# Loops over tiles replaced by code written out for every tile, in a four-layer graph network kernel

## The edit

`in_steps` no longer makes a loop: all steps of all stages are written out, in the same order, with constant addresses and wait values. `Tile` loses its loop register. All callers pass no engine and no `unrolled` any more. The steps, their lags, the buffers and the attention's programs are as before (the sorting by step and then by place in the list gives the order that the old straight code had).

```diff
 class Tile:
-    def __init__(self, loop, offset):
-        self.loop, self.offset = loop, offset
+    def __init__(self, offset):
+        self.offset = offset
...
     def times(self, size, add=0):
-
-        if isinstance(self.loop, int):
-            return self.offset * size + add
-        return self.loop * (UNROLL * size) + (self.offset * size + add)
-
-    def turn(self, size, slots=UNROLL):
-
-        whole = (self.offset // slots + 1) * size
-        return whole if isinstance(self.loop, int) else self.loop * size + whole
+        return self.offset * size + add
...
     def has(self, back):
-
-        return not isinstance(self.loop, int) or self.offset >= back
+        return self.offset >= back
...
-def in_steps(eng, n, stages, unrolled=False):
-
-
-    deepest = max(lag for lag, _ in stages)
-    first = -(-(deepest + UNROLL) // UNROLL)
-    last = n // UNROLL
-
-    def straight(steps):
-        for s in steps:
-            for lag, stage in stages:
-                if 0 <= s - lag < n:
-                    stage(Tile(0, s - lag))
-
-    if unrolled or last - first < 2:
-        straight(range(n + deepest))
-        return
-    straight(range(first * UNROLL))
-    with eng.Fori(first, last) as i:
-        for j in range(UNROLL):
-            for lag, stage in stages:
-                stage(Tile(i, j - lag))
-    straight(range(last * UNROLL, n + deepest))
+def in_steps(n, stages):
+
+
+    order = []
+    for k, (lag, _) in enumerate(stages):
+        for t in range(n):
+            when = lag(t) if callable(lag) else t + lag
+            if when is not None:
+                order.append((when, k, t))
+    for _, k, t in sorted(order):
+        stages[k][1](Tile(t))
...
-                in_steps(sp, NT, [(0, load_next), (3, load_weights), (7, store)])
+                in_steps(NT, [(0, load_next), (3, load_weights), (7, store)])
```

More of the change, by code:

```diff
@@ L71, in landed @@
     def landed(self, tile, back=0):
-        return tile.turn(16, len(self.sems)) + (self.bases[self.place(tile)] - 16 * back)
+        return self.bases[self.place(tile)] + 16 * (tile.offset // len(self.sems) + 1 - back)
     def used(self, n):
@@ L220, in stage @@
                 def stage(t):
-                    if isinstance(t.loop, int) and t.offset < DC * len(self.jobs):
+                    if t.offset < DC * len(self.jobs):
                         chunk(eng, t.offset)
@@ L353, in scatter_records @@
                         rec[:, t.offset, :], None).then_inc(scattered.sem(t), 16)
-                in_steps(pool, ET, [(0, scatter_records)], unrolled=True)
+                in_steps(ET, [(0, scatter_records)])
             @block.scalar
@@ L371, in copy_hot @@
                     nc.scalar.activation(hot_hi_t[:, t.half, :], p_hot[t.half][:], ACT.Copy).then_inc(hot_copied.sem, 1)
-                in_steps(act, ET, [(0, copy_hot)])
+                in_steps(ET, [(0, copy_hot)])
             @block.vector
@@ L474, in _ @@
                 dve.wait_ge(src_all_done, 1)
-                in_steps(dve, ET, [(0, make_table), (3, sum_rank), (2, rank)])
+                in_steps(ET, [(0, make_table), (3, sum_rank), (2, rank)])
                 dve.wait_ge(nodes_mm, 1)
@@ L532, in look @@
                                      start=True, stop=True).then_inc(looked.sem, 1)
-                in_steps(pe, ET, [(0, turn), (1, look)])
+                in_steps(ET, [(0, turn), (1, look)])
                 pe.wait_ge(last_pos_done, 1)
@@ L712, in load_weights @@
                 def load_weights(t):
-                    if isinstance(t.loop, int) and t.offset == 0:
+                    if t.offset == 0:
                         weights.load(sp)
@@ L718, in prefetch @@
                 def prefetch(t):
-                    if isinstance(t.loop, int) and t.offset == 0:
+                    if t.offset == 0:
                         load_first(sp)
                 if to_nodes:
-                    load_weights(Tile(0, 0))
+                    load_weights(Tile(0))
                 else:
-                    in_steps(sp, ET, [(0, store), (0, load_weights), (8, prefetch)])
+                    in_steps(ET, [(0, store), (0, load_weights), (8, prefetch)])
                 if to_nodes:
@@ L742, in gpsimd @@
                 if to_nodes:
-                    in_steps(pool, ET, [(4, gather_own), (0, gather), (10, scatter)], unrolled=True)
+                    in_steps(ET, [(4, gather_own), (0, gather), (10, scatter)])
                 else:
-                    in_steps(pool, ET, [(0, gather)], unrolled=True)
+                    in_steps(ET, [(0, gather)])
             def scalar(act):
@@ L763, in scalar @@
                     stages += [(6, norm("squares", act)), (6, norm("std", act)), (8, norm("apply", act))]
-                in_steps(act, ET, stages)
+                in_steps(ET, stages)
                 if late_jobs:
@@ L823, in vector @@
                 if to_nodes:
-                    in_steps(dve, ET, [(7, norm("rstd", dve)), (5, residual), (7, norm("shift", dve)),
+                    in_steps(ET, [(7, norm("rstd", dve)), (5, residual), (7, norm("shift", dve)),
                                        (2, low), (1, run_sums),
@@ L827, in vector @@
                 else:
-                    in_steps(dve, ET, [(1, run_sums), (2, low), (4, rows_out),
+                    in_steps(ET, [(1, run_sums), (2, low), (4, rows_out),
                                        (7, weights.early(weights.low_chunk, dve))])
@@ L852, in product @@
                         .then_inc(product_done.sem, 1)
-                in_steps(pe, ET, [(0, turn), (3, product)])
+                in_steps(ET, [(0, turn), (3, product)])
             def close():
@@ L931, in load @@
                         sp.wait_ge(x_plus_beta.sem, x_plus_beta.upto(t, UNROLL))
-                n = NREST if isinstance(t.loop, int) and t.offset == NT - 1 else P
+                n = NREST if t.offset == NT - 1 else P
                 sp.dma_start(xs[0:n, t.slot, :], x_dram[bass.ds(t.times(P), n), :])\
@@ L940, in load_first @@
                 for n in range(UNROLL):
-                    load(sp, Tile(0, n))
+                    load(sp, Tile(n))
             def sync(sp):
@@ L993, in gpsimd @@
                 if inner:
-                    in_steps(pool, NT, [(0, fetch), (1, add_beta)], unrolled=True)
+                    in_steps(NT, [(0, fetch), (1, add_beta)])
                 else:
-                    in_steps(pool, NT, [(0, fetch), (5, apply_twice)], unrolled=True)
+                    in_steps(NT, [(0, fetch), (5, apply_twice)])
             def scalar(act):
@@ L1012, in split_weights @@
                 def split_weights(t):
-                    if isinstance(t.loop, int) and t.offset == 0:
+                    if t.offset == 0:
                         act.wait_ge(product_done.sem, product_done.all(ET))
                     weights.early(weights.high_chunk, act)(t)
-                in_steps(act, NT, stages + [(5, split_weights)])
+                in_steps(NT, stages + [(5, split_weights)])
             def vector(dve):
@@ L1081, in vector @@
                               (0, low), (4, ratio)]
-                in_steps(dve, NT, stages + [(6, weights.early(weights.low_chunk, dve))])
+                in_steps(NT, stages + [(6, weights.early(weights.low_chunk, dve))])
             def tensor(pe):
@@ L1110, in tensor @@
                     pe.wait_ge(whole_weight_in, 16)
-                    in_steps(pe, NT, [(0, whole_product)])
+                    in_steps(NT, [(0, whole_product)])
                 else:
-                    in_steps(pe, NT, [(0, turn), (1, product)])
+                    in_steps(NT, [(0, turn), (1, product)])
             def close():
@@ L1275, in pairs_of @@
                 def pairs_of(t):
-                    return [Tile(0, n) for n in range(5 * t.offset // 2, min(5 * (t.offset + 1) // 2, ET))]
+                    return [Tile(n) for n in range(5 * t.offset // 2, min(5 * (t.offset + 1) // 2, ET))]
                 def rows_free(act, t):
@@ L1312, in defaults @@
                             if n.has(2):
-                                store_pair(Tile(0, n.offset - 2))
+                                store_pair(Tile(n.offset - 2))
                             if n.offset == ET - 1:
-                                store_pair(Tile(0, n.offset - 1))
+                                store_pair(Tile(n.offset - 1))
                                 store_pair(n)
@@ L1323, in load_nodes @@
                                      .partition_broadcast(P)).then_inc(node_row_in.sem(t), 16)
-                    in_steps(sp, ET, [(0, defaults), (4, load_nodes)], unrolled=True)
+                    in_steps(ET, [(0, defaults), (4, load_nodes)])
                     for s, v in out_scattered.used(ET):
@@ L1358, in scatter @@
                             .then_inc(out_scattered.sem(t), 16)
-                    in_steps(pool, ET, [(0, gather), (7, ev_low), (7, gather_own), (18, scatter)], unrolled=True)
```

(13 more changed lines are left out.)

## What the kernel has to compute

```python
# layer 0
msg = h[dst] @ W_neigh.T + b_neigh
neigh = segment_sum(msg, src) / maximum(deg, 1)
out = relu(h @ W_self.T + b_self + neigh)
x = layernorm(h + layernorm(h + out) * gamma + beta)
# layer 1
agg = segment_sum(x[dst], src)
x = layernorm(x + relu(x @ self_w.T + self_b + agg @ neigh_w.T + neigh_b))
# layer 2
agg = segment_sum(x[dst] * edge_weight[:, None], src)
x = layernorm(x + agg @ weight.T)
# layer 3: attention over the edges of a source, 8 heads
q, k, v = split(x @ W)
alpha = segment_softmax(sum(q[src] * k[dst]) per head, src)
x = layernorm(x + segment_sum(alpha * v[dst], src))
```

## Where the time went without the edit

| what | value |
|---|---|
| time, median of 3 runs | 1640.92 us (1640.46 to 1645.88) |
| profiled execution: its time | 1634.73 us |
| profiled execution: its span | 1632.6 us, 25640 instructions |
| PE busy | 1409.1 us (86%) |
| DVE busy | 1211.5 us (74%) |
| ACT busy | 884.7 us (54%) |
| POOL busy | 785.7 us (48%) |
| DMA moved | 333.50 MB, mean 204 GB/s |
| instruction queues | 25 packets, 0.41 MB, and 45 packets, 0.36 MB |

### Profiler output for the unedited kernel

One profiled execution on the slowest core, in us unless ns is written; L12 is line 12 of the kernel. 1 busy time (PEld: TensorE's weight loads), 2 busy tenths in 40 slices (PEclk: granted clock), 3 DMA queues, 4 the chain that ended last, 5 costly groups with the idle time before them and its releaser, 6 DMA issues. The chain is left out here.

```text
span 1632.6 us, 25640 instructions
## 1 busy us (share of the span) xinstructions
PE 1409.1 (86%) x6032; PEld 1019.2 (62%) x6032; DVE 1211.5 (74%) x3291; ACT 884.7 (54%) x1983; POOL 785.7 (48%) x765
## 2 busy tenths in 40 slices
PE   1749999999998699999999949885889999999961
PEld 1338883444443588777777737663777788888850
DVE  8969877999999788676666648775357777776773
ACT  2212216777777221287777747776345655555543
POOL 2743216666664332254554546776223445454535
PEclk9869999999999799999999979998899999999985
DMA  3037538989996555498999965654989933333312
GB/s 116 2 108 255 162 126 261 292 297 300 298 302 235 181 189 165 150 300 300 311 298 304 312 222 162 181 179 165 348 275 293 312 112 107 99 107 95 106 62 86
DMA packets 155002, 333.50 MB, mean 204 GB/s; under 512 B 21409, under 2 KB 26569, under 8 KB 154677
## 3 DMA queue, kind: packets, MB, share of 16 engines
q1 hardware_dynamic: 112212, 201.74, 35.8%
q0 software_dynamic: 42720, 130.99, 26.7%
HBM read 213.59 MB, written 123.98 MB: 207 GB/s over the span
## 5 line engine op out<-in xcount | busy, mean ns | idle before, releaser
L1105 PE MATMUL pp_n<-w_self_whole,xt 128*128 128x512 f32 x632 | 276.9, 597 | 3.6 <-DVE y_outer L1063 3.5
L1105 PEld LDWEIGHTS pp_n<-w_self_whole,xt 128*128 128x128 f32 x632 | 116.1, 190 | 163.8 <-issue 129.4
L662 PE MATMUL pp_e<-w_hi,edge_hi 128*128 128x512 f32 x480 | 199.7, 416 | 0.1
L642 POOL DMA_INDIRECT g<-neigh_rows,node_idx x158 | 153.3, 970 | 91.6 <-DMA neigh_rows<-rows 52.2
L757 ACT ACTIVATE edge_hi<-sums 128x512 fp32r<-128x512 f32 x120 | 75.3, 628 | 221.6 <-DVE sums L790 218.7
L662 PE MATMUL pp_e<-w_hi,edge_lo 128*128 128x512 f32 x480 | 189.8, 396 | 0.0
L662 PE MATMUL pp_e<-w_lo,edge_hi 128*128 128x512 f32 x480 | 188.9, 393 | 0.0
L790 DVE TENSOR_TENSOR_SCAN sums<-same_run,sums,pt_e 128x128 f32<-128x128 f32 (+1 forms) x468 | 185.6, 458 | 1.8 <-issue 0.2
L1035 DVE TENSOR_TENSOR pp_n<-pp_n,g 128x512 f32<-128x512 f32 x158 | 110.3, 698 | 61.1 <-PE pp_n L662 42.6
L1341 POOL TENSOR_TENSOR ev_lo<-ev,ev_hi 128x512 fp32r<-128x512 f32 x40 | 51.6, 1290 | 213.2 <-ACT ev_hi L1403 213.2
L842 PE MATMUL pt_e<-ident,e 128*128 128x128 f32 x480 | 78.7, 291 | 69.0 <-ACT e L750 37.4
(11 more groups left out here) (214 smaller groups left out, 3670.3 us busy)
## 6 DMA issues: line engine op xcount, KB each, us to landing
values<-done SPq DMA_DIRECT2D x234, 256.0 KB, 5.2
neigh_rows<-rows SPq DMA_DIRECT2D x80, 256.0 KB, 2.0
xt<-in_x_turned SPq DMA_DIRECT2D x79, 256.0 KB, 5.3
x<-in_x SPq DMA_DIRECT2D x78, 256.0 KB, 5.2
x<-values SPq DMA_DIRECT2D x78, 256.0 KB, 4.3
pair<-values SPq DMA_DIRECT2D x39, 512.0 KB, 5.8
out_x<-pair SPq DMA_DIRECT2D x39, 512.0 KB, 6.7
w_stage<-in_L_gnn_W SPq DMA_DIRECT2D x3, 1024.0 KB, 5.5
```

What stands on the lines that cost most here:

```text
L642: nc.gpsimd.indirect_dma_start(to[:, landed.place(t), :], None, x_dram, bass.IndirectOffsetOnAxis(ap=indices[:, t.offset:t.offset + 1], ax ...
L662: last = nc.tensor.matmul(bank, a[:, c, :], w[slot][:, c, w_cols], start=(c == 0 and a is hi and w is w_hi), stop=(c == DC - 1 and a is lo))
L1105: last = nc.tensor.matmul(bank(t), xt[:, t.slot, c, :], w_self_whole[:, c, :], start=c == 0, stop=c == DC - 1)
```

## Timing with the edit

New time over old: 0.9864, so faster.

The kernel took 1619.88 us (median of 4 runs, 1618.23 to 1620.24) against 1640.69 us before (4 runs, 1640.29 to 1645.88): a ratio of 0.9864, 95% interval 0.9843 to 0.9885, so 19 to 26 us faster. The forecast was 1627 us, with a range of 1616 to 1640. The profiled execution after spans 1618.4 us, the one before 1632.6 us. These two are 14.2 us apart and the medians 20.8 us; most of the difference is that the profiled execution before was a quick one for its kernel (1634.73 us against a median of 1640.69).

A forecast was written before the change was run, and what follows sets the result against it. Where the change acts, TensorE or the data feeding it was taken as the limit. Terms of 5 + 8 + 1 = 14 us off 1640.9 gave 1627 us, 8 times in 10 between 1616 and 1640 us.

The forecast's parts named there:

- 5 us in the node stage of layer 0: First node stage: four tiles without a seam take 13.7 us, not 14.0; 0.3 us in some 17 turns, 5 us.
- the sum of 14: Whole kernel: 5 us first node stage, 8 us second, 1 us rank loop, together 14 us off 1640.9 us.
- One wait in four tiles speaks for a loop end on the SP queue or on VectorE: Second node stage: TensorE's row-load waits, 13.8 us apart, come from a loop end on one of these engines.
- 15 us for the waits of the stage: Second node stage: row-load waits, 11.7 us in 200 us, come to 15 us over the whole stage.
- 8 of 15 us back in this stage, because DMA is at a share of 0.92: Second node stage: only 8 us return; DMA already runs at 304 GB/s and dense running needs some 6% more.
- The rival of the forecast by which bandwidth holds the loads and nothing is gained: Node stages: loads held by bandwidth, no gain, time stays at 1639 us; a result within 0.3% had chance 0.21.
- issue hole of 0.65 us: First node stage: hole at 340.88 in TensorE's weight loads, where others show 0.24 us, taken as a four-tile seam.
- 1 us from the rank loop: Rank loop before the edge stages: writing it out gives 1 us at most.
- The way to the slower side: Whole kernel: fetching straight programs through busy DMA costs 0.05 us per tile program or stalls engines; 1652 us, slower with 0.08.

## Looking back

### Why the prediction was right, and where its reasons were not

**Outcome.** The kernel was forecast at 1627 us, faster, and took 1619.88. The medians are 20.8 us apart (the ratio of 0.9864 is 22 us), the forecast was 14: 5 us in the node stage of layer 0, 8 in that of layer 1, 1 in the rank loop.

**The main cause.** By the traces it lies in the node stage of layer 1, 13.7 us of the 14.2 us between them. A row buffer is freed by VectorE's sum and filled again through the SP queue, four tiles ahead. From the end of a product TensorE leaves 6.4 us until it wants the row of four tiles later. The loops of VectorE and of the SP queue made the load leave 1.8 to 2.1 us after the product, and 1.66 us with everything written out: VectorE's sum came up to 0.28 us later on the first tiles of a loop turn, and the SP queue took about 0.15 us more on every tile. A landing takes 4.1 to 4.3 us in the median. By the medians 2.05 and 4.3 make 6.35 us, at the limit, and 1.66 and 4.1 make 5.8 us, below it. TensorE's waits for row loads fell from 12.8 us to 2.8 us. With the queue and VectorE alone written out, the kernel took 1615.26 us against 1640.07 us, all of the gain; with a sum made 0.93 us later in the straight kernel the waits came back (17.3 us) and it took 1643.08 us, with no loop in it. With either engine alone written out, 2.3 us (VectorE) and 1.1 us (the SP queue) of these waits were left. That the moment of issue decides over the waits is shown by these runs. How it does is shown in part only: the landings waited for took 5.2 to 5.8 us, which moving the issue by 0.4 us wouldn't have covered, and from 720 to 900 us the landings of over 5 us fell from 15 of 51 to 2 of 55.

**Where the sum of 14 came out by luck.** By the traces the kernel gained 14.2 us, almost exactly the forecast, but not by its terms: 13.7 us in the node stage of layer 1 in place of 8, 4.6 in that of layer 0 in place of 5, 1.5 lost ahead of the first edge stage in place of 1 gained, and 2.6 lost in the remaining parts, of which the forecast had none. Losses that weren't foreseen made up for the term that was too small. The 7 us by which 1627 is above the median of 1619.88 are another matter: 6.6 us of the 20.8 between the medians stand in no trace.

**"One wait in four tiles speaks for a loop end on the SP queue or on VectorE": the inference was wrong, the engines were right.** The period is that of the ring of four buffers, which by chance is that of the loop body. With a body of eight tiles there were 13 waits where there had been 14, those in the regular stretch still about 14 us, four tiles, apart, none of them for a load that a loop end had made late, and the stage lost only 3.6 us. The two engines named are those whose loops made the wait, though, and a part of the delay is the loop end as forecast: VectorE's sum was latest, by 0.25 to 0.28 us, on the two tiles behind it, and in the middle of the stage before the change TensorE's waits were for the loads of the second of these tiles. What the forecast missed is that the delay acts through the ring, together with the landing, so that a repair of either engine takes nearly all of the wait. Its 15 us for the waits of the stage were 12.8.

**"8 of 15 us back in this stage, because DMA is at a share of 0.92": too small.** It was 13.7 us, and this is the term that was mis-sized. The share rose to 0.96 and the rate from 304 to 325 GB/s, and the median landing did not get longer (4.3 to 4.1 us). A share of 0.92 was not a ceiling; the transfers waited for their issue. The rival of the forecast by which bandwidth holds the loads and nothing is gained (1639 us) fails on the same numbers.

**"5 us in the node stage of layer 0": right in size, wrong in engine.** The forecast read an issue hole of 0.65 us in TensorE's weight loads as the loop end's, once in four tiles. But before the change every tile start had such a hole (0.47 to 0.74 us), and the profile named VectorE's result as what three of four waited for. With TensorE still looping and VectorE written out the holes were gone, and the stage took 277.1 us against 284.4; with the SP queue written out and VectorE looping they stayed (286.7 us). VectorE was the engine without slack there: in 150 us of the looped kernel it was busy for 137.9 and waited for 3.8, and the other 8.3 us went between its instructions, where the register work is. The steady pace went from 14.0 to 13.7 us for four tiles, as forecast.

**Part of that was given back.** Four small subtractions that split the next weights run on VectorE early in this stage. Alone one takes 0.68 us, and 1.75 us where it meets an addition on GpSimd. In the kernel after, the two engines' timelines (VectorE's first and then GpSimd's):

```profile
278.85 1.75 DVE L187 TENSOR_TENSOR w_lo<-w_stage,w_hi 128x512 fp32r<-128x512 f32 x1
```

```profile
278.76 1.29 POOL L960 TENSOR_TENSOR xb<-x,gamma_beta 128x512 f32<-128x512 f32 x1 [0.66 <-DVE y_outer L1043]
```

GpSimd's began at 278.76 and ended at 280.05; VectorE's ended at 280.60, 0.55 us later, so it did its work after the other was done. After the change all four subtractions ran into an addition that had begun before them, two did before it. (Where the subtraction began first it took its 0.68 us, and the addition up to 1.82 us in place of 1.29.) Over the eight traces the stage falls into four groups: VectorE looping 284.4 us with two such meetings, 286.7 and 286.2 with four; VectorE straight 277.1, 277.4 and 277.4 us with two, 279.8 and 279.4 with four. So VectorE's loops cost 7 us and two meetings more cost 2.3 us (by the subtractions themselves 2 x 1.07). The Trainium skill ("SBUF — State Buffer", Who interferes with whom) says that a VectorE instruction with two SBUF inputs contends with a GpSimd instruction that reads SBUF, because its second input comes through the read interface that the two engines share, and that the shared pair is an exclusive lock; these rows agree.

**"1 us from the rank loop": nothing.** The loop itself ended earlier (last look-up at 88.1 us against 90.2). But what came out of it waits for GpSimd, which issues one scatter in 1.27 us, while VectorE makes an index in 1.25 us before and 1.15 us after. The last scatter was issued at 96.14 us where it had been 94.47: two scatters issued during the weight subtractions took 1.35 and 1.51 us in place of 0.97. Two had run during them before as well and took 0.96 and 1.00 us, and one took 1.45 us with VectorE still looping and the SP queue written out, so it isn't VectorE's pace as such; what decides is open. The first product came 1.5 us later.

**The way to the slower side** was that fetching straight code through busy DMA engines would stall: it priced each new tile program at 0.05 us and came to 1652 us. Instruction traffic did nearly double, 0.77 to 1.44 MB, but in the node stage of layer 1, at a DMA share of 0.96, a tile without a wait took 3.21 us with TensorE written out as with its loops kept. In 150 us of the other node stage the straight VectorE shows two idle spots that no release explains, of 0.4 and 0.3 us.

**Open.** Least settled is how the 22 us split. With the node stage of layer 1 alone left looping, the kernel still gained 13 us by its median (1626.83 us against 1640.07), though its trace shows the stage and its waits unchanged at 270.1 us. That gives this stage 9 us, with an interval of about 3 to 15, where the traces give 13.7, and leaves the rest to parts in which the traces show 0.5 us in all. Why the median execution before is 6 us above the profiled one has no trace either. Why long landings come back at the period of the ring, and become rare when the loads leave a little earlier, was not tested. The 2.8 us lost after the last q product appeared in none of the other traces of straight kernels; in this one ScalarE's wait for the transfer of the last rows grew by as much, from 19.6 to 22.4 us.

### What to carry to other kernels

When an engine waits at a fixed period for a load, compare the period with the buffer ring before the loop body, look at which tiles the waits fall on, and add up the circle: product, the operation that frees the buffer, issue, landing. If the landing's median is within a few tenths of a microsecond of what is left, 0.15 us of register work on an engine of the circle can be worth 15 us over 79 tiles, as it was in the traces here on the SP queue, and one repair took nearly the whole gain. Look at the long landings too and not only at the median: they are what is waited for, and their number is no constant of the kernel. Writing out a loop pays on the engine that has no slack and on the queue that feeds the circle; on TensorE and ScalarE it paid nothing here.

### What the runs showed that was not expected

- A transfer share of 0.92 at 304 GB/s left room: with VectorE and the SP queue written out the same stage ran at 0.96 and 327 GB/s, with a median landing of 3.8 us in place of 4.3 and, of the half that can be followed, none over 5 us.
- The kernels' own spread differs. The straight kernel and the one with VectorE and the queue straight ranged over 2 us (1618.23 to 1620.24) and 5 us (1611.1 to 1615.71), four runs each; the kernel before over 16 us in 11 runs (1631.56 to 1647.74) and 10 us in 21 others, and the straight one with the late sum over 14 us in ten. The runs are too few to tell that the row-load waits make it, and the kernel with VectorE alone straight, which has few waits, ranged over 16 us too.
- How often VectorE's operations run into GpSimd's additions, for 1.07 us each time, changes from kernel to kernel without a change of order on either engine: twice or four times in the node stage of layer 0, and either with VectorE looping or straight.
